# A graph network kernel: edge loads split by rows, two waits left out of a phase's end, edges counted 16 columns to a product

**Profiler page.** How to read it: one execution, slowest core, us unless ns; L and a number is a source line. 1 busy time by engine, 2 the same in 40 slices (tenths; PEclk the granted TensorE clock), 3 DMA queues, 4 the chain that set the end, 5 groups by cost and what they waited for, 6 DMA issues and landing times. The chain is left out here.

```text
span 14275.1 us, 194787 instructions
## 1 busy us (share of the span) xinstructions
PE 5915.9 (41%) x49303; PEld 4889.8 (34%) x49304; DVE 8192.2 (57%) x17300; ACT 4286.9 (30%) x8244; POOL 9668.0 (68%) x10331
## 2 busy tenths in 40 slices
PE   3555555511111111111178633333333333388998
PEld 3555555411101111111168622222222222236997
DVE  6999999933343334334388844444444444467887
ACT  1888888800000000000078600000000000053334
POOL 0666666677777777777767557777777777704774
PEclk6777777755555555555599866666666666699999
DMA  2000000033333333333334323322322232274332
GB/s 68 9 9 9 9 9 9 9 88 89 87 84 91 88 88 87 87 89 86 81 122 140 101 71 81 82 81 80 82 82 79 82 82 81 78 248 128 104 105 76
DMA packets 1108753, 1129.16 MB, mean 79 GB/s; under 512 B 667728, under 2 KB 807632, under 8 KB 1108432
## 3 DMA queue, kind: packets, MB, share of 16 engines
q1 hardware_dynamic: 819920, 661.83, 16.7%
q0 software_dynamic: 228864, 241.63, 8.6%
q10 hardware_dynamic: 59904, 224.95, 4.0%
HBM read 848.31 MB, written 279.45 MB: 79 GB/s over the span
## 5 line engine op out<-in xcount | busy, mean ns | idle before, releaser
L1645 POOL DMA_INDIRECT big<-b_d,big x3328 | 3179.5, 955 | 1195.9 <-issue 966.1
L1112 POOL DMA_INDIRECT big<-h_d,big x3328 | 3210.6, 965 | 1024.6 <-issue 962.2
L1166 PE MATMUL ps<-big 128*128 x3328 | 634.4, 371 | 3578.1 <-PEq L159 3565.8
L1166 PEld LDWEIGHTS ps<-big 128*128 128x128 bf16 x3328 | 483.3, 152 | 3729.0 <-issue 3725.8
L1719 PE MATMUL ps<-big 128*128 x3328 | 559.9, 319 | 2765.6 <-PEq L159 2765.1
L1197 DVE TENSOR_TENSOR HA<-big 128x1024 f32<-128x1024 f32 x208 | 254.8, 1225 | 2477.6 <-DVEq L159 2476.2
L1317 PE MATMUL ps<-big 128*128 128x130 f32 (+1 forms) x6656 | 1460.1, 301 | 179.6 <-issue 178.6
L1719 PEld LDWEIGHTS ps<-big 128*128 128x128 bf16 x3328 | 420.2, 146 | 3082.2 <-issue 3077.9
L1758 DVE TENSOR_TENSOR big<-ps,big 128x1024 f32<-128x1024 f32 x208 | 254.6, 1224 | 2002.5 <-DVEq L159 2002.5
L1971 POOL TENSOR_SCALAR big<-iota_f,big 128x128 f32<-128x128 f32 x1456 | 850.1, 604 | 814.7 <-DMA big<-rec_d 494.0
L800 ACT ACTIVATE big<-big 128x512 bf16<-128x512 bf16 x1984 | 1228.9, 707 | 288.9 <-ACTq L159 288.9
(11 more groups left out here) (409 smaller groups left out, 14567.1 us busy)
## 6 DMA issues: line engine op xcount, KB each, us to landing
big<-e_d SPq DMA_DIRECT2D x416, 512.0 KB, 3.2
rows_d<-big ACTq DMA_DIRECT2D x208, 544.0 KB, 2.8
big<-rows_d SPq DMA_DIRECT2D x208, 544.0 KB, 3.4
HA<-slots_d SPq DMA_DIRECT2D x208, 512.0 KB, 3.7
big<-slots_d SPq DMA_DIRECT2D x208, 512.0 KB
e_d<-big ACTq DMA_DIRECT2D x208, 512.0 KB
big<-rec_d SPq DMA_DIRECT2D x832, 64.0 KB, 3.2
big<-h_d,big POOLq DMA_INDIRECT x3328
```

The lines of the kernel that those rows point to most:

```text
L1112: gp.indirect_dma_start(G[g][:, t * ROW:(t + 1) * ROW], None, h0_d, bass.IndirectOffsetOnAxis(idx[g][:, t:t + 1], 0)).then_inc(gath[g], 16)
L1166: m = t.matmul(XS[h][:, n, 0:3 * D + 3], OT3[g % 2][:, o, :], T0x[:, ds((chunks[o // 2] + steps[o // 2]) * TW if o % 2 else chunks[o // 2] ...
L1645: gp.indirect_dma_start(G[g][:, t * D:(t + 1) * D], None, b_d, bass.IndirectOffsetOnAxis(idx[g % 2][:, t:t + 1], 0)).then_inc(gath[g], 16)
```

**Old kernel.**

- time, median of 3 runs: 14280.81 us (14270.75 to 14292.7)
- profiled execution, its time: 14276.82 us
- profiled execution, span: 14275.1 us
- busy over the span: PE, PEld, DVE, ACT, POOL: 41%, 34%, 57%, 30%, 68%
- mean granted clock of TensorE: 0.689

**Computes.**

```python
edge_index = jnp.stack([src, dst])
h = relu(layernorm(x))
x = x + L0(h, edge_index, L0_weight)
#   L0: h = mobius_matvec(weight, h); weights from sqdist(h[src], h[dst]); segment_sum by src
h = relu(layernorm(x))
x = x + L1(h, edge_index, edge_attr_4, ...)
#   L1: [h[src], h[dst], attr] @ Wm1, bn, relu, @ Wm2, bn, relu; segment_sum by src; two node products
return x
```

**Modification.**

- x: only the last chunk of `X` is cleared ahead of the load, and the load of the other chunks doesn't wait for it.
- Edge loads: each of the two loads of 127 rows becomes one of 112 rows and one of 15.
- Phase end: SyncE no longer waits for the store of `ROWS` nor for the blank fill. `ROWS` lies at the end of `big`, out of the way of the next phase's first buffers; VectorE waits for the store after the one-hot rows, SyncE and GpSimd once more ahead of reading the table; GpSimd waits for the fill ahead of the first scatter.
- Counting: 16 edge columns to a product in place of 8, so 202 products of 128 weight columns and 208 moving ones in place of 403 of 64 and 104. The edge columns are padded from 3224 to 3232 with a digit that matches none.

```diff
-                v.memset(X[:, :, :], 0.0).then_inc(s_c, 1)
+                v.memset(X[:, NCH - 1, :], 0.0).then_inc(s_c, 1)
...
-                sp.wait_ge(s_c, 1)
                 full = (NCH - 1) * P
                 sp.dma_start(X[:, 0:NCH - 1, :], x[0:full, :].rearrange("(c p) d -> p c d", p=P)).then_inc(s_ld, 16)
+                sp.wait_ge(s_c, 1)
                 sp.dma_start(X[0:N - full, NCH - 1, :], x[full:N, :]).then_inc(s_ld, 16)
...
-        ROWS = take(NC * ROW).rearrange("p (c w) -> p c w", w=ROW)
+        ROWS = big[:, ROWS_AT:BIG - P - TB].rearrange("p (c w) -> p c w", w=ROW)
...
                 for t_, a_ in ((s_i, src), (d_i, dst)):
-                    sp.dma_start(t_[0:P - 1, :], a_[0:(P - 1) * COLS].rearrange("(p j) -> p j", p=P - 1)).then_inc(s_edges, 16)
+                    for p0, p1 in ((0, 112), (112, P - 1)):
+                        sp.dma_start(t_[p0:p1, :], a_[p0 * COLS:p1 * COLS].rearrange("(p j) -> p j", p=p1 - p0)).then_inc(s_edges, 16)
...
                 sp.wait_ge(s_v, 82)
-                sp.dma_start(h0_d.rearrange("(c p) w -> p c w", p=P), ROWS).then_inc(s_st, 16)
-                sp.wait_ge(s_st, 48)
-                sp.wait_ge(s_edges, 64)
-                sp.wait_ge(s_blank, 32)
+                sp.dma_start(h0_d.rearrange("(c p) w -> p c w", p=P), ROWS).then_inc(s_table0, 16)
+                sp.wait_ge(s_st, 32)
+                sp.wait_ge(s_edges, 96)
...
+        NJ = 16
+        HCOLS = -(-COLS // NJ) * NJ
+        assert NHI * NLO >= NC and NLO * NJ == P
...
-        joint2 = ps[0:NLO * NLO, 512:512 + NHI * NLO]
-        joint = joint2.rearrange("p (h j) -> p h j", j=NLO)
+        joint2 = ps[:, 512:512 + NHI * NJ]
+        joint = joint2.rearrange("p (h j) -> p h j", j=NJ)
...
+                v.memset(Hd[:, COLS:], -1.0).then_inc(s_clr, 1)
+                v.memset(Ld[:, COLS:], 0.0).then_inc(s_clr, 1)
...
+                v.wait_ge(s_table0, 16)
                 v.wait_ge(s_cast, 2)
...
-                    for m in range(w // NLO):
-                        step = w // NLO
+                    for m in range(w // NJ):
+                        step = w // NJ
                         last = t.matmul(joint2, LO[b][:, m:NLO * w:step], HI[b][:, m:NHI * w:step], start=(n == 0 and m == 0),
-                                        stop=(n == len(PARTW) - 1 and m == w // NLO - 1))
+                                        stop=(n == len(PARTW) - 1 and m == w // NJ - 1))
...
+                gp.wait_ge(s_blank, 32)
                 scatter(0, 0)
...
+                sp.wait_ge(s_table0, 16)
                 sp.dma_start(R0, h0_d.rearrange("(c p) w -> p c w", p=P)).then_inc(s_table, 16)
...
+                gp.wait_ge(s_table0, 16)
```

More of the change, by code:

```diff
@@ L109, in build @@
         blank_i = big[:, BIG - P - TB:BIG - P].bitcast(I32)
+        ROWS_AT = BIG - P - TB - NC * ROW
+        s_blank, s_table0 = nc.alloc_semaphore("blank"), nc.alloc_semaphore("table0")
         top = [0]
@@ L265, in build @@
         s_v, s_a, s_t, s_w, s_st = (sem(f"n0_{k}") for k in "vatws")
-        s_edges, s_blank = sem("n0_edges"), sem("n0_blank")
-        assert top[0] <= BIG - P
+        s_edges = sem("n0_edges")
+        assert top[0] <= ROWS_AT
         g_tr, g_cp, g_mm, g_out = (sem(f"n0g_{k}") for k in ("tr", "cp", "mm", "out"))
@@ L451, in build @@
         g8, dsum, dest = take(NW), take(NW), [take(NW) for _ in range(2)]
+        assert top[0] <= BIG - P
         late = HA[:, 3 * COLS + 2 * JNC:NC * (D + AGW)]
@@ L462, in build @@
         NHI, NLO = 13, 8
-        assert NHI * NLO >= NC and COLS % NLO == 0
+        NJ = 16
+        HCOLS = -(-COLS // NJ) * NJ
+        assert NHI * NLO >= NC and NLO * NJ == P
         PW = 496
[L465 to L468, removed]
+        PARTW = [min(PW, HCOLS - c) for c in range(0, HCOLS, PW)]
+        assert all(w % NJ == 0 for w in PARTW)
+        I0, Hd = take_early(COLS, I32), take_early(HCOLS // 2, BF16)
+        Ld = big[:, late_at:late_at + HCOLS // 2].bitcast(BF16)
+        LO = [big[:, late_at + HCOLS // 2 + b * (NLO * PW // 2):late_at + HCOLS // 2 + (b + 1) * (NLO * PW // 2)].bitcast(BF16)
               for b in range(2)]
-        assert late_at + COLS // 2 + NLO * PW <= late_end
+        assert late_at + HCOLS // 2 + NLO * PW <= late_end
         HI = [HA[:, 3 * COLS // 2 + b * (NHI * PW // 2):3 * COLS // 2 + (b + 1) * (NHI * PW // 2)].bitcast(BF16) for b in range(2)]
-        joint2 = ps[0:NLO * NLO, 512:512 + NHI * NLO]
-        joint = joint2.rearrange("p (h j) -> p h j", j=NLO)
+        joint2 = ps[:, 512:512 + NHI * NJ]
+        joint = joint2.rearrange("p (h j) -> p h j", j=NJ)
         cnt = take_early(NHI * NLO)
@@ L476, in build @@
         pj_i, pl_i, pj, pl = take_early(1, I32), take_early(1, I32), take_early(1), take_early(1)
-        m_j, m_l, row_of = take_early(NLO), take_early(NLO), take_early(NHI)
-        diag = take_early(NHI * NLO)
-        diag3 = diag.rearrange("p (h j) -> p h j", j=NLO)
+        m_j, m_l, row_of = take_early(NJ), take_early(NLO), take_early(NHI)
+        diag = take_early(NHI * NJ)
+        diag3 = diag.rearrange("p (h j) -> p h j", j=NJ)
         tot_i = take_early(NC, I32)
@@ L546, in _ @@
                 link(v.tensor_scalar(I1, s_i, 7, NLO - 1, ALU.logical_shift_right, ALU.bitwise_and))
-                link(v.tensor_copy(Ld, I1))
+                link(v.tensor_copy(Ld[:, 0:COLS], I1))
                 v.wait_ge(s_cast, 1)
@@ L550, in _ @@
                 v.memset(zc, 0.0).then_inc(s_clr, 1)
-                v.tensor_scalar(pj_i, iota_pi[:, :], NLO - 1, None, ALU.bitwise_and).then_inc(s_clr, 1)
-                v.tensor_scalar(pl_i, iota_pi[:, :], 3, None, ALU.logical_shift_right).then_inc(s_clr, 1)
+                v.memset(Hd[:, COLS:], -1.0).then_inc(s_clr, 1)
+                v.memset(Ld[:, COLS:], 0.0).then_inc(s_clr, 1)
+                v.tensor_scalar(pj_i, iota_pi[:, :], NJ - 1, None, ALU.bitwise_and).then_inc(s_clr, 1)
+                v.tensor_scalar(pl_i, iota_pi[:, :], 4, None, ALU.logical_shift_right).then_inc(s_clr, 1)
                 v.memset(zeros, 0.0).then_inc(s_bl, 1)
-                v.wait_ge(s_clr, 3)
+                v.wait_ge(s_clr, 5)
                 v.tensor_copy(pj, pj_i).then_inc(s_clr, 1)
                 v.tensor_copy(pl, pl_i).then_inc(s_clr, 1)
-                v.wait_ge(s_clr, 5)
-                v.tensor_scalar(m_j, iota_f[:, 0:NLO], pj, None, ALU.is_equal).then_inc(s_clr, 1)
+                v.wait_ge(s_clr, 7)
+                v.tensor_scalar(m_j, iota_f[:, 0:NJ], pj, None, ALU.is_equal).then_inc(s_clr, 1)
                 v.tensor_scalar(m_l, iota_f[:, 0:NLO], pl, None, ALU.is_equal).then_inc(s_clr, 1)
@@ L574, in _ @@
                 v.wait_ge(s_hist, 1)
[L575 to L581, removed]
+                v.wait_ge(s_clr, 9)
+                link(v.tensor_tensor(diag3, joint, m_j.unsqueeze(1).to_broadcast([P, NHI, NJ]), ALU.mult))
+                link(v.tensor_reduce(row_of, diag3, AX, ALU.add))
+                link(v.tensor_tensor(cnt.rearrange("p (h l) -> p h l", l=NLO), row_of.unsqueeze(2).to_broadcast([P, NHI, NLO]),
+                                     m_l.unsqueeze(1).to_broadcast([P, NHI, NLO]), ALU.mult))
                 v.sem_inc(s_cntd, 1)
@@ L735, in _ @@
                     t.wait_ge(h_rdy, (n + 1) * (NLO + NHI))
-                    for m in range(w // NLO):
-                        step = w // NLO
+                    for m in range(w // NJ):
+                        step = w // NJ
                         last = t.matmul(joint2, LO[b][:, m:NLO * w:step], HI[b][:, m:NHI * w:step], start=(n == 0 and m == 0),
-                                        stop=(n == len(PARTW) - 1 and m == w // NLO - 1))
+                                        stop=(n == len(PARTW) - 1 and m == w // NJ - 1))
                     last.then_inc(h_used if n < len(PARTW) - 1 else s_hist, 1)
                 t.wait_ge(s_cntd, 1)
-                t.matmul(ps[:, 0:NC], ones[0:NLO * NLO, :], cnt[0:NLO * NLO, 0:NC], start=True, stop=True).then_inc(s_mm, 1)
+                t.matmul(ps[:, 0:NC], ones[:, :], cnt[:, 0:NC], start=True, stop=True).then_inc(s_mm, 1)
                 for b in range(2):
@@ L783, in _ @@
                 a.wait_ge(s_v, 1)
-                a.activation(Hd, I0, ACT.Copy).then_inc(s_cast, 1)
+                a.activation(Hd[:, 0:COLS], I0, ACT.Copy).then_inc(s_cast, 1)
                 a.wait_ge(s_v, 4)
```

**Outcome.** The kernel needs nearly the same time, 0.38% less.

| | before | after |
|---|---|---|
| median of 6 runs | 14275.54 us | 14220.5 us (14216.44 to 14223.74) |
| ratio after to before | | 0.9962, 95% interval 0.9952 to 0.9972 |
| span of the profiled execution | 14275.1 us | 14219.4 us |

(The median of 14280.81 us shown ahead was of three runs; three more brought it to 14275.54.)

The account below looks back on a forecast made before the run. The prediction took the first 306 of 14281 us to be set in turn by the input load, VectorE's chain, SyncE's queue and TensorE. Its terms, 5 + 50 + 5 = 60 us less, gave 14221 us, range 14188 to 14244.

Parts of the forecast that it names:

- Input: Load of x, issued at 7.56 us behind the clearing of X, can start near 2 us: about 5 us less.
- Edge loads spread: Edge loads split in 112 and 15 rows spread over DMA engines and end some 60 us sooner; fill ends before VectorE's chain.
- Phase end: Without the waits the next phase begins some 4 us after VectorE's chain ends: 216 - 166 = 50 us less.
- Counting: TensorE's products: about two cycles per moving column, 202 products at 362 ns, 73 us, 3 us less; 5 taken.
- the allowance: In counting, 5 us taken over 3: a heavier fixed part would give about 10 us less, a 2.4 GHz clock near 38.
- The way to the other side: Store still issued at 189.6 us, products some 100 ns longer, counting 18 us more: 14277 us; no separate chance given.
- The sum: Whole kernel: 5 us input, 50 phase end, 5 counting, together 60 us less, 14281 - 60 = 14221 us.

**Why the prediction was right, and where its terms missed.**

The main cause of the gain is the end of the second block. Before, the 127-row edge loads moved 26 GB/s and held SyncE's queue, and the blank fill's issue behind them held it to 189.6 us, the last 19 us and more with only about one DMA engine of 16 at work (a share of 0.07 from 170 to 189 us); the store of the node rows went out only then, and the phase waited for it to land. That made 53.9 us between the last instruction of VectorE's chain and the first one of the next phase. After, that gap is 1.7 us. The prediction named this chain (loads through one engine, fill, store, wait) and put its end at 50 us less; the traces show 52.2.

Both halves of it were then tested. With the split loads kept and the waits for fill and store put back, the kernel was 29.5 us faster than before in place of 55.0, and the gap 25.3 us, the store's own flight. With the waits left out and the loads of 127 rows back, it was 26.1 us faster, and the gap 29.0 us, the queue's. Both kernels keep the earlier load of x and the wider products. Neither half carries the gain alone, and their prices, 24 and 28 us by the start of the next phase, add up to the 52 us of the phase's end. Of those 28 us, 22 are a stretch in which the DMA share was 0.07 at 22 GB/s. It fits one engine that still had edge rows to move when the fill came, with a sixteenth of the fill behind them. As an estimate for the kernel before: the two loads at 27 GB/s last to about 149 us, that sixteenth at 22 GB/s another 39, to 188, and the queue was free at 189.6. This tail was read from the traces and not tested by itself.

Point by point:

- **Input, forecast 5 us: 7.4 measured.** The load of x had been taken to start near 2 us. It starts at 0.85 us, as nothing holds it, and VectorE's chain ends 7.4 us sooner. The term was undersized by 2 us.
- **Edge loads spread, forecast to end some 60 us sooner.** The right mechanism, undersized: the last edge issue leaves the queue at 23.3 us in place of 116.0, 93 us sooner (this is the issue; the time at which the rows land is not read here), and the fill's last issue is through at 78.7 in place of 189.6. It changed nothing in the sum, since VectorE's chain ends at 154.9 us either way. The Trainium skill, page "DMA: Bandwidth & Descriptors", section "Why a DMA increments its semaphore by 16 and not by 1", says that a transfer takes the largest number of engines up to 16 that divides the slowest dimension on both of its sides, and gives one engine for 127 partitions. The traces agree: a DMA share of 0.06 with loads of 127 rows, and with 112 and 15 rows 0.61 at 146 GB/s from 20.6 to 23.3 us, before the fill is issued, and 1.00 with the fill behind them.
- **Phase end, forecast 50 us with some 4 us from the chain's end to the next phase: 52.2, with 1.7.** The way from the chain's end to the next phase is shorter than was allowed for.
- **Counting, forecast 5 us, of which 3 from two cycles per moving column and 2 as an allowance for a fixed part or a faster clock: 3.8 measured** (76.3 to 72.5 us of products). The mechanism was right and the allowance wasn't due: a product of 208 columns took 359 ns where 362 had been worked out, and the clock stayed at 0.50. Twice the width in half the products leaves the number of moving columns as it was, 403 x 104 = 41,912 against 202 x 208 = 42,016, and with their stride each costs about two cycles of 1.2 GHz (189 ns x 1.2 / 104 = 2.18 cycles before, 359 ns x 1.2 / 208 = 2.07 after). With the weights alone packed a product still took 357 ns. With the moving columns read in runs of 16 neighbours as well, it took 121 ns in the mean, and that kernel was 91.6 us faster than the one before. So the cost lay in the stride of the moving operand, and not in the number of products or in the weight loads; only a kernel with strided weights and packed moving columns was not run.
- **The way to the other side, a store still issued at 189.6 us and 100 ns more per product for weights no longer hidden (14277 us): neither happened.** Its sum also left out the 5 us of the input: its own terms give 14272 us. The store was issued at 154.9 us, and a weight load took 144 ns beside a product of 359.
- **The sum.** The forecast was 60 us; up to the first scatter the traces show 62.8, and the whole kernel 55.0. That the time itself, 14221 us, was met within 1 us is luck in part: it was counted down from a median of three runs of the kernel before, 5 us over the median of six. The 7 us that are given back lie behind the changed part. The last loop over the tiles alone takes 9.1 us more in the trace after. That loop took 1175.1 us in the one trace of before and 1179.6 to 1184.2 us in the five others. It has the same instructions in all of them, so this may be chance in the one trace of before or a small effect of what lies ahead. As a whole that run was not a short one, 14276.8 us against the median of 14275.5, and the 55.0 us come from six runs of each kernel, so the smaller gain is not one trace's accident. Where the 7 us go stays open.

The Trainium skill, page "SBUF — State Buffer", section "Door 1: The DMA port swizzle (why `[64,N]` ≈ `[32,N]`)", states that accesses that each go to another line of 16 bytes pay a penalty. The stride here was 124 bytes before and 62 after, and the doubled cost of a column agrees with it; at runs of 32 bytes a column cost 95 ns x 2.4 / 208 = 1.10 cycles.

**What to carry to other kernels.**

Before a wait is taken out at a phase's end, look at the queue of the engine that does the waiting: here half of what the wait seemed to cost was an issue held behind a slow load, and leaving out the waits alone brought only half the gain. A load of 127 rows showed itself by a DMA share of 0.06, one sixteenth, over its stretch; splitting off the 15 rows beyond a multiple of 16 cost one more issue. Such a load also slows what comes behind it in the queue: the last 20 us or so of the fill that followed ran on about one engine. Products twice as wide saved only 3.8 of 76.3 us, as the number of moving columns stayed the same: find what one moving column costs first, and if that is about two cycles, change the order in which it is read.

**What the runs showed of the hardware that had not been expected.**

- The granted clock stayed at 0.50 through 72 us in which TensorE was busy without a gap on strided moving columns (and likewise in the 77 us before the change). With the weights alone packed it stayed at 0.50 as well. With the weights packed and the moving columns in runs of 16, the same 202 products had the upper level for stretches (1.00 from 187 to 190 us, 0.82 in the mean from 173 to 200), though TensorE was then idle now and again (21.15 us busy of 27). In these rows the engine's busy time doesn't tell which clock was granted.
- Writing the low digit's one-hots in runs of 16 elements costs VectorE 2.63 us for 8 instructions of 496 columns in place of 1.67, 15.8 us for 48 in place of 10.0, and VectorE was what TensorE waited for in that kernel. Writing them with every element apart costs 54.0 us for 48 in place of 10.0, over five times as much.
- Two instructions of the same queue can be in each other's way without any semaphore: SyncE's issue of the second, small fill was held while the large fill ahead of it drained: 54.9 us where the DMA share was 1.00, and 70.7 us where it fell to 0.07 for the last 19, behind the loads of 127 rows.
